# A last batch with a place of its own for its rows, gate weights that stand, and an earlier second layer norm

## The chip, the cores and the metric

The kernel runs on one core of a Trainium2 chip. The metric is the device time of one execution in microseconds. A core has five engines that run their own instruction streams and meet at semaphores: TensorE (PE in the profile), VectorE (DVE), ScalarE (ACT), GpSimd (POOL) and SyncE (SP). SP, ACT and POOL also issue DMA transfers.

## What is computed

One block of a gated cross-attention transformer, for 4 batches of 512 tokens with 256 channels, all float32:

```python
q = layernorm(x)                      # 16 heads of 16, window of 64 tokens on each side
y = window_attention(q, ctx, ctx) @ W_proj.T + b_proj
x = x + tanh(g_xattn) * y
n = layernorm(x)
scores = n @ Wg.T                     # 8 experts
top2, gates = softmax over the two highest scores
x = x + tanh(g_ffn) * sum over the two of gate * (silu(n @ W1.T) * (n @ W2.T)) @ W3.T
```

## The kernel before

The work has two phases. In the first, the batches 0 to 3 go one after the other through attention and then through routing. In the second, the rows of all tokens, sorted by expert in a table in DRAM (`xs`), are read back as 39 tiles of 128 rows, each of which belongs to one expert, and the results are added to `out`.

The order of the first phase is a list of steps (`schedule()`), written out by hand, and every engine walks the same list and does its own share of each step. So a step that is moved in the list moves on every engine. The steps that matter here, for batch b:

- `ln1`, `xn`: the first layer norm. DVE takes statistics, POOL the power -0.5 (the root, into `RS`), DVE writes `XN`. `qturn` turns `XN` on PE; `part1` and `split` cut the result into three bfloat16 parts (`PART`), and DMAs stack them into `QS` and `KS`.
- `smax`: 24 units per batch. PE computes scores in 160-column bands, DVE takes the row maxima (`MX`). `mrow` and `mturn` turn the maxima, and a DMA of ACT's queue puts them as three more rows into `QS`. Only then can `score` (PE, with exp on ACT) and `pv` begin.
- `pturn`, `proj`: the projection, and on DVE the residual into `X`. `ln2`: statistics on DVE, the root on POOL (`RS2`); `xn2`: DVE writes `XN2`.
- `gturn`, `gate`: PE turns `XN2`, ACT or DVE copies it to `TS`, and PE multiplies: the turned tokens are the weights in the array, and the 8 columns of `WG` stream. DVE copies the scores to `SC`.
- `top2`, `ediff`, `rank`, `gates`: the choice of two experts, the place of each row in the table (`POS`; needs counts over all tokens before, on PE), and the gate values.
- `send`: POOL issues one indirect DMA for each 128 tokens and each of the two choices, from `XR` to `xs`: 8 for a batch. `XR` holds the token as two float16 halves (high, low), the destination and the gate.
- `table`: DVE computes which expert each of the 39 tiles has.

The last batch (b = 3) is routed in two halves of two tiles each (`routed`); there the steps carry 0 or 1. Its steps are a list of their own (`last`), mixed with `whigh` and `wlow`, which cut the expert weights into two float16 halves on ACT and DVE. `post(b, v)` says where the steps of the batches 0 to 2 stand among the 16 rounds v of the attention of the next batch. Before, all batches use the one `XR`, so ACT waits for the sends of the batch before (`sent`) before it writes the new rows.

At the start of the second phase, SP, ACT and PE wait for all sends, SP and ACT also for the `pad` rows that fill the last tile of each expert. Then SP reads the first row of a tile into registers, issues the transposing load, and does so four times; PE runs eight matmuls without use (`keep_warm`) and starts with `hidden`, the two hidden products of a tile.

## Time and profile before

| | |
|---|---|
| time, median of 3 runs | 447.45 us (445.59 to 448.74) |
| the profiled execution | 444.46 us, of which the span from the first to the last instruction is 442.1 us |
| instructions | 9844 |
| busy: PE, DVE, ACT, POOL | 361.3, 294.3, 189.6, 131.5 us |
| first `score` of batch 0 | 47.6 us |
| last `pv` of batch 3 | 236.4 us |
| last row of the table landed | 273.3 us |
| second tile of the second phase starts on PE | 280.5 us |

The profile is of one execution. Its times are counted from the start of the span. A row of a timeline has the start, the length, the engine, the line of the kernel and the operation with output<-input; "x4" says that four instructions are merged in it. What stands in brackets is how long the engine was idle before and who released it. A queue is written with a q (SPq, ACTq).

### The profile page before, as it was taken

Reading aid. Unit: us, or ns where it says so; the run is one execution under the profiler, and the core shown is the slowest. Engines: PE = TensorE matmul, PEld = TensorE weight load, DVE = VectorE, ACT = ScalarE, POOL = GpSimd, SP = SyncE. Lnnn points to the kernel's source line nnn. Section 1 sums busy time; section 2 is a strip of 40 time slices with the busy share of each in tenths; the row PEclk is TensorE's granted clock in tenths of the full one; section 3 lists DMA queues with packets and bytes.
Section 4 is the critical chain, followed back from the end, with each engine's and each line's share of the span. In section 5 each row is a group of like instructions: output and inputs, shape, how many; then the busy total and the mean of one; then the engine's idle time right before and its main releaser. Section 6 shows DMA issues by size and latency. Waiting matters only on the chain. (4 is left out here: it accounts for less than half of the span.)

```text
span 442.1 us, 9844 instructions
## 1 busy us (share of the span) xinstructions
PE 361.3 (82%) x3266; PEld 197.9 (45%) x3270; DVE 294.3 (67%) x695; ACT 189.6 (43%) x325; POOL 131.5 (30%) x105
## 2 busy tenths in 40 slices
PE   2768897798857899879788632999999999999980
PEld 1234364465633566436354420355545555544540
DVE  4498689947899679965998689654545545544540
ACT  2000553453633535445987370344444444444430
POOL 1061070001106410150205434023533443433453
PEclk9985899999998998989899755999999999999996
DMA  5995499659316949120336515489898888887663
GB/s 161 245 272 151 139 358 377 152 156 406 109 51 203 272 103 347 49 90 7 137 96 228 202 49 156 83 127 159 138 121 139 146 136 138 134 140 127 118 108 42
DMA packets 101722, 70.35 MB, mean 159 GB/s; under 512 B 72159, under 2 KB 92959, under 8 KB 101535
## 3 DMA queue, kind: packets, MB, share of 16 engines
q1 hardware_dynamic: 87286, 57.37, 48.7%
q0 software_dynamic: 7584, 10.92, 13.8%
q10 hardware_dynamic: 6812, 1.55, 2.4%
q8 instruction: 23, 0.38, 0.3%
q14 instruction: 17, 0.14, 0.1%
HBM read 30.26 MB, written 13.42 MB: 99 GB/s over the span
## 5 line engine op out<-in xcount | busy, mean ns | idle before, releaser
L787 ACT ACTIVATE PR<-PK 128x384 f32<-128x384 f32 (+1 forms) x128 | 66.2, 545 | 81.1 <-PE PK L1302 80.7
L735 POOL DMA_INDIRECT out<-PR,XG x39 | 60.8, 1558 | 104.9 <-DMA out<-PR,XG 65.0
L967 DVE TENSOR_REDUCE MX<-PS 128x3 f32<-128x480 f32 (+1 forms) x84 | 47.8, 598 | 16.1 <-PE PS L1262 15.5
L721 POOL DMA_INDIRECT xs<-XR,POS x32 | 34.7, 1083 | 55.6 <-DVE XR L1139 34.7
L1297 PE MATMUL PK<-CB 128*128 128x384 bf16 (+1 forms) x128 | 47.7, 373 | 3.9 <-DMA QS<-MT 2.3
L849 ACT ACTIVATE VA<-VA 128x512 f16<-128x512 f32 x39 | 24.6, 630 | 57.2 <-DVE VA L1164 57.2
L1302 PE MATMUL PK<-QS,KS 99*128 99x192 bf16 (+1 forms) x256 | 47.5, 268 | 0.0
L1167 DVE TENSOR_TENSOR VA<-VA 128x512 f16<-128x512 f32 x39 | 27.0, 692 | 27.1 <-ACT VA L849 26.5
L1318 PE MATMUL PY<-PR,VA 128*32 128x192 f32 (+1 forms) x512 | 39.3, 374 | 0.7 <-ACT PR L787 0.7
L1302 PEld LDWEIGHTS PK<-QS,KS 99*128 99x128 bf16 x256 | 25.9, 101 | 13.8 <-issue 2.0
L1262 PE MATMUL PS<-KS,QS 96*32 96x160 bf16 (+2 forms) x896 | 31.9, 238 | 0.0
L1031 DVE TENSOR_REDUCE MXW<-W1S 128x1 f32<-128x1024 f32 x24 | 28.5, 1208 | 4.6 <-DMA W1S<-w 4.6
L1164 DVE SCALAR_TENSOR_TENSOR VA<-PT,DOWN,VA 128x512 f32<-128x512 f32 x20 | 15.0, 751 | 23.5 <-PE PT L1383 23.5
L1383 PE MATMUL PT<-W1S,PR 128*128 x120 | 29.2, 379 | 0.4 <-DMA PR<-xs 0.4
L1255 PE MATMUL PS<-CB 128*128 128x96 bf16 (+2 forms) x168 | 22.4, 216 | 8.4 <-DVE MX L967 8.0
L1383 PE MATMUL PT<-KS,PR 128*128 x120 | 29.2, 379 | 0.0
L1164 DVE SCALAR_TENSOR_TENSOR VA<-PS,DOWN,VA 128x512 f32<-128x512 f32 x19 | 14.3, 751 | 21.9 <-PE PS L1383 21.9
L1383 PE MATMUL PS<-W1S,PR 128*128 x114 | 27.7, 379 | 0.5 <-DMA PR<-xs 0.5
L1383 PE MATMUL PS<-KS,PR 128*128 x114 | 27.7, 379 | 0.0
L1204 PE MATMUL PY<-CB 128*128 128x512 bf16 x34 | 13.7, 578 | 15.0 <-DMA xs<-XR,POS 11.6
L843 ACT ACTIVATE VA<-PT,DOWN 128x512 f32<-128x512 f32 x20 | 13.7, 686 | 26.8 <-PE PT L1383 26.8
L1297 PEld LDWEIGHTS PK<-CB 128*128 128x128 bf16 x128 | 12.8, 100 | 22.7 <-ACT PR L787 11.7
(211 smaller groups left out, 653.8 us busy)
## 6 DMA issues: line engine op xcount, KB each, us to landing
W1S<-w SPq DMA_DIRECT2D x24, 512.0 KB, 6.8
QS<-PART SPq DMA_DIRECT2D x42, 128.0 KB, 2.8
KS<-PART SPq DMA_DIRECT2D x36, 128.0 KB, 4.6
PART<-w SPq DMA_DIRECT2D x6, 512.0 KB, 5.3
X<-x SPq DMA_DIRECT2D x4, 512.0 KB, 9.4
W1S<-ctx_t SPq DMA_DIRECT2D x4, 512.0 KB, 6.1
C<-ctx_in SPq DMA_DIRECT2D x4, 512.0 KB, 7.6
C<-w SPq DMA_DIRECT2D x4, 512.0 KB, 4.3
```

The costliest lines, as they stand in the source:

```text
L721: pool.indirect_dma_start(xs[:, :], bass.IndirectOffsetOnAxis(POS[:, t, k:k + 1], 0), XR[:, t, k, :], None).then_inc(sent, 16)
L735: pool.indirect_dma_start(out[:, :], bass.IndirectOffsetOnAxis(XG[:, j, 0:1].bitcast(U32), 0), YO[:, j % 4, :], None, compute_op=ALU.add). ...
L787: nc.scalar.activation(PR[:, n % P_BUFS, 2 * pair:2 * pair + 2, 0:w], PK[pair][:, 0:2 * w].rearrange("p (h q) -> p h q", h=2), ACT.Exp).th ...
L967: nc.vector.tensor_reduce(MX[:, b % 2, t, heads.start:heads.stop:DB], max_bank(i)[0][:, 0:nh * BAND].rearrange("p (h c) -> p h c", h=nh), ...
L1031: nc.vector.tensor_reduce(MXW[:, (i // E + 1) % 3, i % E:i % E + 1], WRAW[:, i % E], AX.X, ALU.max, apply_absolute_value=True).then_inc(w_ ...
L1164: nc.vector.scalar_tensor_tensor(out=HS[:, j % 2, :], in0=P2[j % 2][:, :], scalar=DOWN[:, 1:2], in1=SIL[:, j % 2, :], op0=ALU.mult, op1=AL ...
L1167: nc.vector.tensor_tensor(HH[:, j % 4, 1, :], HS[:, j % 2, :], HH[:, j % 4, 0, :], ALU.subtract).then_inc(f_low, 1)
L1262: last = nc.tensor.matmul(s[QUAD * j:QUAD * (j + 1), h, c0:c1], QS[0:PARTS, b % 2, heads[h], q0:q0 + QUAD], KS[0:PARTS, b % 2, heads[h], l ...
L1297: nc.tensor.matmul(bank_, ident_b, CB[:, C_MT + c0:C_MT + c0 + w].unsqueeze(1).to_broadcast([P, 2, w]), start=True, stop=False, skip_group ...
L1302: last = nc.tensor.matmul(bank_[:, h, :], KS[0:ROWS, b % 2, hh, kt * P:(kt + 1) * P], QS[0:ROWS, b % 2, hh, lo:hi], start=False, stop=(h = ...
L1318: last = nc.tensor.matmul(PY[QUAD * h:QUAD * (h + 1), lo:hi], VA[:, b % 2, kt, heads_of(g)[h], :], PR[:, n % P_BUFS, h, 0:hi - lo], start= ...
L1383: last = nc.tensor.matmul(bank_[:, 0:n], turned[:, s, blk, :], WF[w][:, bass.ds(e * (2 * CHUNK) + t * CHUNK + blk * n, n)], start=(i == 0) ...
```

## The change

1. **Opening.** `ln1` and `xn` of batch 1 stand before the 24 `smax` units of batch 0; before, they stood among them. SP loads the tokens of batch 1 right after the constants.
2. **Gate.** The weights of the gate, padded with zeros to 32 columns, are the stationary operand, and the 128 tokens of a tile stream, one tile to each quarter of the array's columns. The scores come out turned, so ACT copies them to `GX` and PE turns them back (a new step `gback`), after which DVE copies all four tiles at once (in batch 3 two). For the batches 0 to 2 the two gate steps become one, and `gback` stands one round later, ahead of `top2`.
3. **Choice.** One comparison in place of a cast and two comparisons; one product and one sum over both choices, which writes whole numbers directly, in place of four operations and a cast. In batch 3, PE adds up the counts of the tiles before, which DVE did with one to three additions.
4. **A place of its own.** The rows of batch 3 lie in `XRL`, in the part of `X` that the batches 0 to 2 had; the wait is now for their `out` transfer (`x_out`) and no longer for `sent`. The destinations are written ahead (`dests`), the positions have two places (`POS2`). ACT writes the high halves at `xn2`.
5. **Roots ahead of two sends.** The sends of batch 2 for its last tile (2 of 8) are a step `others`, behind the roots of both halves of batch 3.
6. **The second phase.** SP, ACT and PE read their first registers before they wait for the sends. ACT issues its four pad transfers (`pads`) in the list, before it loads the table for silu.

```diff
-             ("stack", 0, 0), ("part1", 1, 0), ("split", 1, 0), ("vcopy", 0)]
+             ("stack", 0, 0), ("ln1", 1), ("xn", 1), ("part1", 1, 0), ("split", 1, 0), ("vcopy", 0)]
     smax = [("smax", 0, u) for u in range(NS * TPB)]
-    steps += smax[0:10] + [("ln1", 1)] + smax[10:16] + [("xn", 1)] + smax[16:]
-    steps += [("mrow", 0), ("mturn", 0), ("qturn", 1), ("part1", 1, 1), ("split", 1, 1), ("stack", 1, 0),
+    steps += smax + [("mrow", 0), ("mturn", 0), ("qturn", 1), ("part1", 1, 1), ("split", 1, 1), ("stack", 1, 0),
...
-    last = ["high", "low", ("yturn", b, NG - 1), ("ynorm", b, NG - 1), ("pturn", b, 0), ("pturn", b, 1), "high", "high", "high",
-            "low", ("proj", b, 0), ("ln2", b, 0), ("proj", b, 1), ("xn2", b, 0), ("ln2", b, 1), ("gturn", b, 0), ("xn2", b, 1),
-            "high", ("gate", b, 0), ("gturn", b, 1), ("top2", b, 0), ("ediff", b, 0), ("rank", b, 0), ("gates", b, 0),
-            ("gate", b, 1), ("send", b, 0), "high", "high", ("scores2", b), ("top2", b, 1), ("ediff", b, 1), ("rank", b, 1),
-            ("gates", b, 1), ("send", b, 1), ("table",)]
+    last = ["high", "low", ("dests",), ("yturn", b, NG - 1), ("ynorm", b, NG - 1), ("pturn", b, 0), ("pturn", b, 1), "high",
+            "high", "high", "low", ("proj", b, 0), ("ln2", b, 0), ("proj", b, 1), "high", ("xn2", b, 0), ("ln2", b, 1),
+            ("others", b - 1, 0), ("gturn", b, 0), ("xn2", b, 1), ("gate", b, 0), ("gback", b, 0), ("gturn", b, 1),
+            ("top2", b, 0), ("ediff", b, 0), ("gates", b, 0), ("rank", b, 0), ("gate", b, 1), ("send", b, 0), "high", "high",
+            ("lows", b, 1), ("gback", b, 1), ("top2", b, 1), ("ediff", b, 1), ("pads",), ("gates", b, 1), ("rank", b, 1),
+            ("send", b, 1), ("table",)]
...
-             [("gate", b, 0), ("gate", b, 1)], [("top2", b, 0)], [("rank", b, 0), ("ediff", b, 0)], [("gates", b, 0), ("send", b, 0)]]
+             [("gate", b, 1)], [("gback", b, 1), ("top2", b, 0)], [("rank", b, 0), ("ediff", b, 0)], [("gates", b, 0), ("send", b, 0)]]
     if b == B - 2:
         at = {1: [("yturn", b, NG - 1), ("ynorm", b, NG - 1)], 2: [("pturn", b, 0)], 3: [("proj", b, 0), ("pturn", b, 1)],
-              4: [("proj", b, 1)], 5: [("ln2", b, 0)], 6: [("xn2", b, 0)], 8: [("gturn", b, 0)], 9: [("gate", b, 0), ("gturn", b, 1)],
-              10: [("gate", b, 1)], 11: [("top2", b, 0)], 12: [("rank", b, 0), ("ediff", b, 0)], 13: [("gates", b, 0), ("send", b, 0)]}
+              4: [("proj", b, 1)], 5: [("ln2", b, 0)], 6: [("xn2", b, 0)], 8: [("gturn", b, 0)], 9: [("gturn", b, 1)],
+              10: [("gate", b, 1)], 11: [("gback", b, 1), ("top2", b, 0)], 12: [("rank", b, 0), ("ediff", b, 0)], 13: [("gates", b, 0), ("send", b, 0)]}
...
-        if step[0] in ("wturn", "wcast", "mturn", "yturn", "pturn", "proj", "gturn", "gate", "rank"):
+        if step[0] in ("wturn", "wcast", "mturn", "yturn", "pturn", "proj", "gturn", "gate", "gback", "rank"):
             pm_use[step] = len(pm_use) + 1
-            by = "ts_ready" if step[0] in ("pturn", "gturn") and by_scalar(step) else "pm_free"
+            by = "ts_ready" if step[0] in ("pturn", "gturn", "gate") and by_scalar(step) else "pm_free"
...
+        XRL = X[:, 0:(B - 1) * TPB, :].rearrange("p t d -> p (t d)")[:, 0:TPB * TOPK * ROW].rearrange(
+            "p (t k r) -> p t k r", t=TPB, k=TOPK)
+        XRH = [[rows[:, :, k, 0:D].bitcast(F16) for k in range(TOPK)] for rows in (XR, XRL)]
+        XRB = XRL[:, :, :, 0:D].bitcast(F16)
...
+        def gate_tiles(step):
+
+            return range(TPB) if step[1] < B - 1 else range(2 * step[2], 2 * step[2] + 2)
...
+            load_x(1)
...
-            sp.wait_ge(table_ready, 1)
-            sp.wait_ge(sent, 16 * NT * TOPK)
-            sp.wait_ge(spare_out, 16 * (1 + E))
...
+            sp.wait_ge(table_ready, 1)
+            first = [row_of(j) for j in range(4)]
+            sp.wait_ge(sent, 16 * NT * TOPK)
+            sp.wait_ge(spare_out, 16 * (1 + E))
             for j in range(4):
-                load(j, row_of(j))
+                load(j, first[j])
...
+                elif kind in ("send", "others"):
+                    b = step[1]
+                    t0, t1, n = routed(b, step[2])
+                    if b == B - 2:
+
+                        t0, t1 = (0, TPB - 1) if kind == "send" else (TPB - 1, TPB)
...
+                if kind == "gate":
+                    n = QUAD * len(gate_tiles(step))
+                    act.wait_ge(pm_full, pm_use[step])
+                    nc.scalar.activation(GX[0:n, :], bank_of(step)[0:n, 0:P], ACT.Copy).then_inc(ts_ready, 1)
...
+                elif kind == "xn2" and step[1] == B - 1:
+                    b, half = step[1:]
+                    t0, t1, _ = routed(b, half)
+                    act.wait_ge(x_out, 16 * (B - 1))
+                    act.wait_ge(xn2_ready, 4 * b + t1)
+                    nc.scalar.activation(XRB[:, t0:t1, :, 0:D], XN2[:, t0:t1, :].unsqueeze(2).to_broadcast(
+                        [P, t1 - t0, TOPK, D]), ACT.Copy, scale=X_SCALE).then_inc(xhigh_ready, 1)
+                elif kind == "pads":
+                    pad_rows(act, range(E // 2, E))
...
-                    chain(nc.vector.tensor_copy(IDF[:, t0:t1, :], I8[:, t0:t1, 0:TOPK]))
-                    iota = CF[:, C_IOTA:C_IOTA + E].unsqueeze(1).to_broadcast([P, nt, E])
-                    for k in range(TOPK):
-                        last = nc.vector.tensor_tensor(
-                            OH[:, k, t0:t1, :], iota, IDF[:, t0:t1, k].unsqueeze(2).to_broadcast([P, nt, E]),
-                            ALU.is_equal)
-                    chain(last)
+
+                    chain(nc.vector.tensor_tensor(
+                        OH[:, :, t0:t1, :], CF[:, C_IOTA:C_IOTA + E].unsqueeze(1).unsqueeze(1).to_broadcast([P, TOPK, nt, E]),
+                        I8[:, t0:t1, 0:TOPK].rearrange("p t k -> p k t").unsqueeze(3).to_broadcast([P, TOPK, nt, E]),
+                        ALU.is_equal))
+                    if b == B - 1:
+                        nc.vector.tensor_tensor(AB[:, t0:t1, :], OH[:, 0, t0:t1, :], OH[:, 1, t0:t1, :],
+                                                ALU.add).then_inc(sel_ready, 1)
+                        continue
...
+                elif kind == "dests":
+                    dve.wait_ge(x_out, 16 * (B - 1))
+                    for k in range(TOPK):
+                        nc.vector.tensor_copy(XRL[:, :, k, D].bitcast(I32),
+                                              CF[:, C_DEST + TPB * (B - 1):C_DEST + TPB * B].bitcast(I32))
...
-                        chain(nc.vector.tensor_tensor(HIT[:, t0:t1, :], OH[:, k, t0:t1, :], SLOT[:, t0:t1, :], ALU.mult))
-                        chain(nc.vector.tensor_reduce(POSF[:, t0:t1, k], HIT[:, t0:t1, :], AX.X, ALU.add))
-                    if b >= 1:
+                    chain(nc.vector.tensor_tensor(HIT[:, :, t0:t1, :], OH[:, :, t0:t1, :],
+                                                  SLOT[:, t0:t1, :].unsqueeze(1).to_broadcast([P, TOPK, nt, E]), ALU.mult))
+                    if 1 <= b < B - 1:
                         dve.wait_ge(sent, 16 * TOPK * TPB * b)
-                    nc.vector.tensor_copy(POS[:, t0:t1, :], POSF[:, t0:t1, :]).then_inc(pos_ready, 1)
+                    with nc.allow_low_precision(reason="whole numbers, of which one is not zero"):
+                        nc.vector.tensor_reduce(POS2[:, b // (B - 1), t0:t1, :].rearrange("p t k -> p k t"),
+                                                HIT[:, :, t0:t1, :], AX.X, ALU.add).then_inc(pos_ready, 1)
...
+                elif kind == "gate":
+                    if step == ("gate", 0, 1):
+                        pe.wait_ge(gate_padded, 1)
+                    turn = ("gturn", step[1], step[2])
+                    pe.wait_ge(ts_ready if by_scalar(turn) else pm_free, freed[turn])
+
+                    for blk in range(DB):
+                        for n, t in enumerate(gate_tiles(step)):
+                            turned = ts_of(("gate", step[1], t // 2))[:, t % 2, blk, :]
+                            last = nc.tensor.matmul(bank_of(step)[QUAD * n:QUAD * (n + 1), 0:P], WG[:, blk, :], turned,
+                                                    start=(blk == 0), stop=(blk == DB - 1), skip_group_check=True)
+                    last.then_inc(pm_full, 1)
+                elif kind == "gback":
+                    n = QUAD * len(gate_tiles(step))
+                    pe.wait_ge(ts_ready, freed[("gate",) + step[1:]])
+                    nc.tensor.transpose(bank_of(step)[:, 2 * P:2 * P + n], GX[0:n, :], ident[0:n, 0:n]).then_inc(pm_full, 1)
+                elif kind == "rank" and step[1] == B - 1:
+                    t0, t1, n = routed(*step[1:])
+                    bank_, nt = bank_of(step), t1 - t0
+                    pe.wait_ge(sel_ready, n)
+
+                    ahead = [(AC[:, TPB, :], 0)] + [(AB[:, t, :], max(0, t + 1 - t0)) for t in range(t1)]
+                    for i, (chosen, first) in enumerate(ahead):
+                        if i == t0 + 1:
+                            pe.wait_ge(sel_ready, n + 1)
+                            nc.tensor.matmul(bank_[:, 0:nt * E], CB[:, C_UP:C_UP + P],
+                                             AB[:, t0:t1, :].rearrange("p t e -> p (t e)"),
+                                             start=False, stop=False, skip_group_check=True)
+                        last = nc.tensor.matmul(bank_[:, first * E:(nt + 1) * E].rearrange("p (t e) -> p t e", e=E),
+                                                CB[:, C_ONE:C_ONE + P],
+                                                chosen.unsqueeze(1).to_broadcast([P, nt + 1 - first, E]),
+                                                start=(i == 0), stop=(i == t1), skip_group_check=True)
...
+            first = [expert(j) for j in range(3)]
             pe.wait_ge(sent, 16 * NT * TOPK)
             keep_warm(8)
             pe.wait_ge(w_low, SPLIT_ORDER.index((2, E // 2)))
-            first = [expert(j) for j in range(3)]
```

DVE at the opening, from the middle of the `smax` units before. Here `ST`, `MV`, `VE`, `RS` and `XN` are the layer norm of batch 1, `MX` the maxima of batch 0:

```order
L967 TENSOR_REDUCE MX<-PS 128x2
L967 TENSOR_REDUCE MX<-PS 128x3
L928 BN_STATS ST<-X 128x6 x4
L931 BN_AGGR MV<-ST 128x2 x4
L933 TENSOR_SCALAR VE<-MV 128x4
L967 TENSOR_REDUCE MX<-PT 128x3
L967 TENSOR_REDUCE MX<-PT 128x2
L967 TENSOR_REDUCE MX<-PS 128x3 x2
L967 TENSOR_REDUCE MX<-PT 128x2
L967 TENSOR_REDUCE MX<-PT 128x3
L937 TENSOR_SCALAR RS<-RS 128x4
L941 TENSOR_SCALAR XN<-X,MV,RS 128x256 x4
```

and after:

```order
L982 CAST PART<-RES 128x1024
L984 TENSOR_TENSOR PART<-RES,PART 128x1024
L951 BN_STATS ST<-X 128x6 x4
L954 BN_AGGR MV<-ST 128x2 x4
L956 TENSOR_SCALAR VE<-MV 128x4
L960 TENSOR_SCALAR RS<-RS 128x4
L964 TENSOR_SCALAR XN<-X,MV,RS 128x256 x4
L990 TENSOR_REDUCE MX<-PS 128x3 x2
L990 TENSOR_REDUCE MX<-PT 128x2
L990 TENSOR_REDUCE MX<-PT 128x3
L990 TENSOR_REDUCE MX<-PS 128x3
```

The five rows of the layer norm have left the stretch of maxima and stand ahead of it.

POOL at the end of the first phase, before. `XR,POS` are the sends of batch 2 (8) and of batch 3 (8), `RS` on 128x2 the roots of the two halves of batch 3:

```order
L706 DMA out<-X 128x4x256
L711 COPY XR<-XR 128x4x256
L721 DMA xs<-XR,POS 18304x258 x8
L704 TENSOR_TENSOR RS<-VE,HALF 128x2 x2
L721 DMA xs<-XR,POS 18304x258 x8
L735 DMA out<-PR,XG 3072x256
```

and after, where `X,POS` are the rows of batch 3 in their new place:

```order
L715 TENSOR_TENSOR RS<-VE,HALF 128x4
L717 DMA out<-X 128x4x256
L722 COPY XR<-XR 128x4x256
L735 DMA xs<-XR,POS 18304x258 x6
L715 TENSOR_TENSOR RS<-VE,HALF 128x2 x2
L735 DMA xs<-XR,POS 18304x258 x2
L735 DMA xs<-X,POS 18304x258 x8
L749 DMA out<-PR,XG 3072x256
```

Two of the eight sends of batch 2 now follow the roots.

PE at the routing of batch 3, from the gate of half 0, before (`WG` is the gate's weights, `TS` and `RES` the turned tokens, `AB` and `AC` the chosen experts and their counts):

```order
L1204 MATMUL PK<-CB 128x512 x8
L1346 MATMUL PK<-CF,XN 128x128 x4
L1358 MATMUL PM<-WG,TS 128x8 x4
L1346 MATMUL PK<-CF,XN 128x128 x4
L1204 MATMUL PS<-CB 128x512 x3
L1367 MATMUL PT<-AB,CB 128x16
L1370 MATMUL PT<-AC,CB 128x16
L1373 MATMUL PT<-AC,CB 128x8
L1358 MATMUL PY<-WG,RES 128x8 x4
```

and after:

```order
L1236 MATMUL PK<-CB 128x512 x8
L1378 MATMUL PK<-CF,XN 128x128 x4
L1401 MATMUL PM<-TS,WG 32x128 x4
L1407 MATMUL PM<-CF,GX 128x64
L1378 MATMUL PK<-CF,XN 128x128 x4
L1236 MATMUL PS<-CB 128x512 x3
L1420 MATMUL PT<-AC,CB 128x24
L1417 MATMUL PT<-AB,CB 128x16
L1420 MATMUL PT<-AB,CB 128x16
L1420 MATMUL PT<-AB,CB 128x8
L1401 MATMUL PY<-RES,WG 32x128 x4
L1407 MATMUL PY<-CF,GX 128x64
```

The turning of half 1 now stands behind the gate's way back of half 0, and the rank has more and smaller products, all of which but one group can run ahead.

## Rows read from the trace of the kernel before

**Rows 1.** The page, part 4: the chain that ended last, by engine.
```profile
PE 33%; DMA 3%; issue 1%; POOL 1%; POOLq 1%; SPq 1%; DVE 0%
```

**Rows 2.** Windows: length, busy (instructions) of PE, PEld, DVE, ACT, POOL, PEclk, DMA share, GB/s.
```profile
7.50:10.30 2.80, 1.93 (x9) 1.70 (x10) 2.75 (x6) 1.06 (x1) 0.00 (x0) 1.00 0.10 28
...
22.40:41.00 18.60, 14.47 (x304) 7.43 (x304) 16.90 (x37) 1.26 (x2) 8.98 (x6) 0.73 0.98 247
...
114.00:140.00 26.00, 18.96 (x252) 11.13 (x252) 22.65 (x73) 12.51 (x23) 6.38 (x6) 0.93 0.27 80
...
249.00:259.00 10.00, 6.95 (x29) 5.44 (x30) 8.11 (x40) 6.29 (x8) 0.69 (x1) 0.51 0.08 27
281.00:430.00 149.00, 147.79 (x760) 74.05 (x759) 75.37 (x154) 64.42 (x115) 56.10 (x36) 1.00 0.80 132
```

**Rows 3.** Timeline of DVE, 23 to 42 us: start, us, work, count, [idle before <-releaser].
```profile
23.14 1.22 DVE L967 TENSOR_REDUCE MX<-PS 128x3 f32<-128x480 f32 x2 [7.16 <-PE PS L1262]
...
28.29 1.39 DVE L928 BATCH_NORM_STATS2 ST<-X 128x6 f32<-128x256 f32 x4
...
35.81 1.73 DVE L941 TENSOR_SCALAR XN<-X,MV,RS 128x256 f32<-128x256 f32 x4
...
40.63 1.15 DVE L967 TENSOR_REDUCE MX<-PT 128x3 f32<-128x480 f32 x2
```

**Rows 4.** Timeline of PE and of ACT's queue, 33 to 48 us.
```profile
33.47 0.34 PE L1255 MATMUL PT<-CB 128*128 128x128 bf16 x2 [3.85 <-DVE MX L967]
...
43.91 1.33 ACTq L778 DMA_DIRECT2D QS<-MT  x1
...
47.58 0.46 PE L1297 MATMUL PK<-CB 128*128 128x384 bf16 x1 [0.54 <-DMA QS<-MT]
```

**Rows 5.** Timeline of PE, 116 to 121 us.
```profile
116.37 1.04 PE L1358 MATMUL PT<-WG,C 128*128 128x8 f32 x8
...
120.64 1.60 PE L1229 MATMUL PT<-CF,XN 128*128 128x128 f32 x8 [1.41 <-DVE XN L941]
```

**Rows 6.** Timeline of POOL, 216 to 266 us.
```profile
216.16 0.85 POOL L706 DMA_DIRECT2D out<-X  x1
...
244.54 0.97 POOL L721 DMA_INDIRECT xs<-XR,POS  x1 [0.30 <-issue]
...
248.08 0.74 POOL L704 TENSOR_TENSOR RS<-VE,HALF 128x2 f32<-128x2 f32 x1
...
259.21 1.32 POOL L721 DMA_INDIRECT xs<-XR,POS  x1 [7.62 <-DVE XR L1139]
...
265.35 1.06 POOL L721 DMA_INDIRECT xs<-XR,POS  x1 [1.01 <-issue]
```

**Rows 7.** Timeline of DVE, 248 to 265 us.
```profile
248.94 0.73 DVE L1026 TENSOR_SCALAR XN<-X,MV,RS 128x256 f32<-128x256 f32 x2 [3.14 <-POOL RS L704]
...
253.66 0.17 DVE L1095 COPY SC<-PM 128x16 f32<-128x16 f32 x1
...
258.19 0.24 DVE L1139 COPY XR<-CF 128x2 int32<-128x2 int32 x2
...
264.34 0.24 DVE L1139 COPY XR<-CF 128x2 int32<-128x2 int32 x2
```

**Rows 8.** The chain in order of time, 268 to 284 us: start, us, what.
```profile
269.24 4.09 DMA xs<-XR,POS
...
274.08 1.33 SPq L631
...
276.13 4.26 DMA PR<-xs
...
280.51 2.76 PE PS L1383 x12
```

**Rows 9.** Timeline of PE at the end of the wait for the sends.
```profile
273.46 3.40 PE L1204 MATMUL PY<-CB 128*128 128x512 bf16 x8 [11.61 <-DMA xs<-XR,POS]
277.27 1.47 PE L1383 MATMUL PT<-W1S,PR 128*128 x6 [0.41 <-DMA PR<-xs]
```

102 lines of the change are left out of this document (47 added, 55 removed).

## The prediction

> **What bounds the kernel now.** I read the chain that ended last first. A third of it is PE's, almost nothing is another engine's [rows 1], and its pieces lie in the second phase, one tile after the other, back to 280.5 us. The window from 281 to 430 us shows why: PE is busy 147.8 of 149 us at the full clock [rows 2]. The change touches nothing in there, so whatever it does must move the start of that phase, and it moves the end by as much. Ahead of it the chain is one line of waits: the second tile waits for its load, which starts at 276.1 us; that load for SP, which begins after the last send has landed (269.24 + 4.09 = 273.3 us) [rows 8]; the last send for POOL's queue; POOL for DVE's gates and positions. The first phase before that is a hand-made order in which PE and DVE wait for each other in turn, so I read it by timeline, at the places that the change touches.
>
> **Opening.** DVE is idle for 7.16 us ahead of the first maximum at 23.14 us [rows 3]. Ten maxima then take 28.29 - 23.14 = 5.15 us, 0.515 each, so 24 would take 12.4 us; with the layer norm of batch 1 among them they last until 40.63 + 1.15 = 41.8 us, that is 18.6 us [rows 3]. So the layer norm costs the maxima 6.2 us here. That includes PE's wait of 3.85 us [rows 4], after which its clock stands at the lower level (0.73 of full on average over 22.4 to 41 us [rows 2]). In its new place the layer norm takes about 1.4 us for the statistics, 1.7 us for `XN` [rows 3], and about 2.3 us for the small operations and POOL's root between them (the same steps of batch 0 take as long; my estimate): 5.4 us in a hole of 7.16. It costs nothing there as long as the tokens of batch 1 have landed at 16 us. Their load is 0.5 MB; the DMA engines are nearly idle from 7.5 to 10.3 us (0.10 busy), and at the 247 GB/s or so that this kernel's busy stretches reach [rows 2] they need 2.1 us. Fully hidden it costs 0, fully in the way of the stacks 2.1 us; I take 0.2.
>
> What is late next is the bias transfer into `QS`: issued at 43.91 us on ACT's queue, waited for by PE at 47.58 us [rows 4], in a time without other transfers. Issued 6 us earlier it runs beside the stacks of batch 1, since the DMA engines are 0.98 busy over 22.4 to 41 us [rows 2]. The transfer lasts 3.7 us alone; in company I allow 0 to 3 us more and take none of it for the sum, because DVE's own chain (maxima, turning, split of batch 1, layer norm of batch 2) does not pass through that transfer and is what PE waits for in the rounds that follow. So the opening gives 6.2 - 0.2 = **6.0 us**, bounds 3 and 6.5. The Trainium skill (DMA: Bandwidth & Descriptors, "Issuing engines are not separate DMA queues") says that transfers of different engines run on the same 16 DMA engines and interleave. By that rule the small bias transfer would share with the stacks instead of waiting for their end, and the loss would be in the lower half of my 0 to 3 us; no row of before shows this transfer in company.
>
> **Batches 0 to 2 in the middle.** DVE is the busier engine where these batches are routed (22.65 of 26 us in the window from 114 us [rows 2]). Each batch loses six small DVE operations: one `SC` copy, one cast, one comparison, one product, one sum, the cast of `POS`. The `SC` copy has 0.17 us [rows 7], and with the step to the next such an operation is 0.2, so 6 x 0.2 = 1.2 us per batch, 3.6 us for three. PE loses 2 x 1.04 us of gate [rows 5] and gets a shorter product (not shown before; between 0.4 and 1.04 us) and a small turning. ACT gets a copy of 128 columns, at most the 0.6 us that its 512-column copies take. Against it stands one new wait: `qturn` of batch 3 must now wait for the `SC` copy of batch 0, which `gback` has moved a round later, behind two maxima. PE waits 1.41 us there today, for `XN` [rows 5]; I expect about 1 us more, and behind it queue the scores of the next round and ACT's exp, of which DVE's own queue hides half. So -0.5 us. Since DVE is not the last to arrive everywhere, I count little more than two thirds of 3.6 and take off the 0.5: **2.0 us**, bounds -1 (the new waits of PE for ACT outweigh it) and 4.
>
> **The last batch.** POOL's root of half 0 starts at 248.08 us, right behind the eighth send; the sixth ends at 244.54 + 0.97 = 245.51 us [rows 6]. DVE idles 3.14 us for the root [rows 7]. With two sends behind the roots it starts 2.5 us earlier; the statistics it needs are written before DVE falls idle at 248.94 - 3.14 = 245.8 us, so next to nothing else holds it. The `dests` copies (two, as the 0.24 us pair in [rows 7]) lie ahead of `ynorm` on DVE and take back 0.2. The two sends themselves (1.27 us apart) fill POOL after the second root, when it is idle until 259.21 us [rows 6].
>
> From there to the first send of batch 3: DVE's `SC` copy is at 253.66 us, 4.7 us after `XN2` [rows 7]. PE's clock is at the lower of its two levels there (0.51 over 249 to 259 us [rows 2]), and I leave it so. The gate's new way (shorter product, copy on ACT, turning) would keep the 4.7 us, but on ACT the copy `GX` stands behind the rows of half 1, which wait for `XN2` of half 1; I get 251.65 us for `SC`, 2.0 earlier rather than 2.5. Between `SC` and the end of the gates at 258.43 us DVE runs 27 instructions in 4.77 us [rows 7]; 17 are left. Ten fewer at 0.18 us is 1.8 us. But the gates now come first and wait for ACT's exp, which stands behind the copy of half 1's turned tokens: 0.4 us back. So the first send starts 2.0 + 1.8 - 0.4 = 3.4 us earlier, at 255.8 us.
>
> The sends of half 1 start at 265.35 us, 1 us after the fourth send of half 0 ended, because DVE's gates end at 264.58 us [rows 6, 7]. In the new order DVE reaches them at about 259.5 us, before POOL has issued the first four (255.8 + 5.1 = 260.9), so the gap shrinks from 1.0 to 0.3 us: 0.7 more. The last send then lands 4.1 us earlier, at 269.2 us. POOL's queue of eight sends is now what ends last, and DVE has 1.4 us to spare.
>
> **The start of the second phase.** After the last landing SP needs 0.75 us to its first load and 2.05 us from one load to the next, of which the issue itself is 1.33 us; the rest is reading registers [rows 8]. Read ahead, the second load starts 0.7 + 0.65 = 1.35 us earlier: 269.2 + 1.45 + 4.26 = 274.9 us landed. But the eight `keep_warm` products take 3.40 us from the landing of the sends [rows 9], and the first tile twice the 1.4 us or so of its first product, so the second tile starts at 269.3 + 3.4 + 2.8 = 275.5 us, not 274.9. Against 280.51 us [rows 8] the last batch and the start together give **5.0 us**, bounds 3 and 6. The pads go out at 259 us on ACT, as soon as DVE has the ends, and are done before the sends.
>
> **Sum.** 6.0 + 2.0 + 5.0 = 13.0 us. The profiled execution took 444.46 us, so it would take 431.5 us. It lies 3.0 us below the median of the runs shown; against that median the time is **434.5 us**, 2.9% faster.
>
> **Rivals.**
> 1. The opening is gained and given back: the transfers of expert weights bound the middle, or the bias transfer is late by its full 3 us and more. For it: the DMA engines are 0.98 busy in the opening [rows 2]. Against it: from 41 us on they idle, and those loads are issued behind steps that move too. Then only 7 to 9 us remain: about 439.5 us.
> 2. The tail does not shrink: POOL's eight sends are slower beside the new traffic, or ACT's in-order copies hold the scores. Against it: two sends stand 0.97 + 0.30 = 1.27 us apart in [rows 6], and that is what the sum uses. That leaves 1 to 2 us of the 5: 438 us.
> 3. The middle gives more, as DVE's operations and PE's gate both count in full: 431.5 us.
> 4. Slower than before: the place of the last rows is free only when `out` of batch 2 has been written, and `dests` waits for that on DVE ahead of `ynorm`, with projection, routing and sends behind it. Each microsecond that the transfer lands after 238.9 us (where DVE came to `ynorm`) is lost; beyond 13 us, from 252 us on, the kernel is slower than before: 449 us if it lands at 253.5. Against it: the transfer is issued at 216.16 us [rows 6], 22 us earlier; a transfer of that size needs 2.1 us at 247 GB/s.
>
> **How the numbers follow.** Forecast 0.68; rival 1 0.13, rival 2 0.07, rival 3 0.10, rival 4 0.02. The bounds of the three terms, not all at one end, make 430 to 439 us; with rival 1 the range is 430 to 440.5 us and leaves out less than 2 in 10. A measurement tells about 1% (4.5 us) from no change. Faster by over 1% (below 443.0): 0.93; within 1%: 0.05; slower: 0.02.
>
> **What would show it.** Right: `BN` statistics of batch 1 on DVE at about 16 us, 24 maxima without a gap ending at 35.6 us, first `score` at 41.5 us, last `pv` at 228.4 us (236.4 - 8); from there to the root of half 0 9.2 us, to the first send of `X` rows 19.4 us; eight sends without a gap of 1 us; second tile at 267.5 us; span 429 us. Wrong: a first `score` later than 44 us, a wait of DVE for the weights that has grown by what the opening gained, PE idle ahead of `qturn` of batch 3 for over 3 us, or a clock of PE below full in the second phase.

## The result: 1.3% faster, less than half of the gain forecast

The changed kernel takes 440.64 us (439.16 to 443.94, 4 runs) where the kernel before takes 446.52 (444.62 to 448.74, 4 runs): ratio 0.9872 (0.9839 to 0.9906), 5.9 us by the medians. Forecast were 434.5 us. The profiled execution took 440.45 us with a span of 438.3 (before: 444.46 and 442.1), 4.0 us less instead of 13.0. In all comparisons of this document the ratio leaves out executions that ran over 1.5% above the fastest of their kernel, and the median keeps them.

**The tail came as forecast.** The timeline of POOL in the changed kernel:

```profile
243.89 0.96 POOL L735 DMA_INDIRECT xs<-XR,POS  x1 [0.30 <-issue]
245.85 0.73 POOL L715 TENSOR_TENSOR RS<-VE,HALF 128x2 f32<-128x2 f32 x1 [1.00 <-DVE VE L1043]
...
249.52 1.03 POOL L735 DMA_INDIRECT xs<-XR,POS  x1 [0.17 <-issue]
...
255.78 1.16 POOL L735 DMA_INDIRECT xs<-X,POS  x1 [3.88 <-DVE POS L1191]
...
264.83 1.50 POOL L735 DMA_INDIRECT xs<-X,POS  x1 [0.30 <-issue]
```

And its chain in order of time:

```profile
264.83 4.38 DMA xs<-X,POS
...
269.26 3.59 PE PY L1236 x8
...
276.68 2.59 PE PS L1447 x12
```

The last `pv` ends at 237.57 us. From there the root comes after 8.3 us (forecast 9.2; 11.7 before [rows 6]) and the first send of `X` rows after 18.2 (forecast 19.4). Eight sends follow without a gap, and the second tile (276.52 us on PE's timeline) comes after 38.95 us instead of 44.15 [rows 8]: 5.2 us won, forecast 5.0. It holds beyond this execution: from the last `pv` to the second tile it takes 37.1 to 39.3 us in the fourteen profiles with the new tail, and 42.6 to 44.5 in the four with the old one.

The number came out by two errors that cancel, though. The first send is 1.2 us earlier than forecast, counted from the last `pv`. From the last landing (269.21 us) to the second tile it then takes 7.3 us and not 6.3:

```profile
272.64 2.74 PE L1447 MATMUL PT<-W1S,PR 128*128 x6
```

The first half of the first tile, priced at 1.4 us, took 2.74 us at the lower clock (0.53 over 272.6 to 275.4 us). In the kernel before, PE waited 0.41 us for this load and the same products took 1.47 us [rows 9].

**What was forecast ahead of the tail did not come.** The last `pv` was to end 8.0 us earlier and ends 1.2 us later (236.36 before). The `YR` of `ynorm`, one per group of heads, is a landmark; eight of the sixteen show where:

```
YR of ynorm, us    before   changed   difference
batch 0, first      59.65    56.65     -3.0
batch 0, second     73.03    71.50     -1.5
batch 1, first     110.44   108.67     -1.8
batch 1, second    126.34   126.56     +0.2
batch 2, first     165.86   165.83      0.0
batch 3, first     211.44   210.15     -1.3
batch 3, third     233.54   233.06     -0.5
batch 3, fourth    238.78   239.41     +0.6
```

**First loss, before 57 us.** DVE's timeline of the changed kernel:

```profile
16.46 1.40 DVE L951 BATCH_NORM_STATS2 ST<-X 128x6 f32<-128x256 f32 x4
...
19.81 1.72 DVE L964 TENSOR_SCALAR XN<-X,MV,RS 128x256 f32<-128x256 f32 x4
24.67 1.22 DVE L990 TENSOR_REDUCE MX<-PS 128x3 f32<-128x480 f32 x2 [3.14 <-PE PS L1294]
...
36.41 1.04 DVE L990 TENSOR_REDUCE MX<-PT 128x3 f32<-128x480 f32 x2
```

The layer norm of batch 1 fits where it was put, and the 24 maxima take 12.8 us (forecast 12.4). But they begin at 24.67, not at 23.14 [rows 3]. SP now issues the load of `X(1)` at 3.17 us, and the transfers ahead of the stacks last longer (DMA share 0.57 over 7.5 to 10.3 us, 0.10 before [rows 2]):

```profile
3.17 0.43 SPq L519 DMA_DIRECT2D X<-x  x1
```

ACT's first copy of the turned context, in the changed kernel and in the kernel before, tells why:

```profile
8.85 1.06 ACT L779 ACTIVATE PART<-W1S 128x1024 bf16<-128x1024 f32 x1 [6.83 <-DMA W1S<-ctx_t]
```

```profile
7.66 1.06 ACT L761 ACTIVATE PART<-W1S 128x1024 bf16<-128x1024 f32 x1 [5.63 <-DMA W1S<-ctx_t]
```

The load of `X(1)` runs beside the turned context of batch 0 (`ctx_t`), whose landing is 1.2 us later. The copy stands at 8.5 to 9.8 us in all nine profiles with this early load and at 7.5 to 8.1 in the ten others. In the sum that load stood with 0.2 us, because I looked at the idle DMA engines from 7.5 us on and not at what was still under way before. Behind the maxima come ACT's queue and PE:

```profile
39.37 1.33 ACTq L796 DMA_DIRECT2D QS<-MT  x1
```

```profile
43.46 0.50 PE L1329 MATMUL PK<-CB 128*128 128x384 bf16 x1 [1.77 <-DMA QS<-MT]
...
45.70 0.63 PE L1329 MATMUL PK<-CB 128*128 128x512 bf16 x1
```

The bias transfer is waited for 4.1 us after its issue, against 3.7 alone [rows 4]. In the other twelve profiles with the new opening whose maxima end before 40 us it took 3.7 to 5.7 us, 4.3 in the middle. The clock stays at its lower level behind this wait until about 50 us (0.51 over 46 to 50 us); behind the same wait of the kernel before it is 0.93 over 47.5 to 50 us and then 1.00. So of the 4.3 us that the end of the maxima is ahead (37.45 for 41.78 us), 3.0 are left at the first `YR`.

**Second loss, 57 to 71 us.** PE in the kernel before, then in the changed one:

```profile
69.59 0.26 PE L1255 MATMUL PS<-CB 128*128 128x64 bf16 x2 [2.27 <-DVE MX L967]
...
70.03 0.39 PE L1297 MATMUL PK<-CB 128*128 128x512 bf16 x1
```

```profile
66.59 0.26 PE L1287 MATMUL PS<-CB 128*128 128x64 bf16 x2 [2.27 <-DVE MX L990]
...
67.03 0.61 PE L1329 MATMUL PK<-CB 128*128 128x512 bf16 x1
...
68.75 0.61 PE L1329 MATMUL PK<-CB 128*128 128x512 bf16 x1
```

The order and the wait are the same, 2.27 us for DVE's maximum. Behind it the same product takes 0.39 us in one trace and 0.61 in the other: the granted clock fell to its lower level (0.63 on average over 66 to 70 us, 1.00 over 66 to 74 us before). DVE, which had been the one waited for, now waits for PE, and 1.5 us of the opening are gone.

**Third loss, 109 to 127 us.** PE and DVE of the changed kernel around `qturn` of batch 3:

```profile
116.74 0.33 PE L1407 MATMUL PT<-CF,GX 128*128 128x128 f32 x1
121.19 1.54 PE L1261 MATMUL PT<-CF,XN 128*128 128x128 f32 x8 [4.12 <-DVE SC L1117]
122.52 0.63 PE L1329 MATMUL PK<-CB 128*128 128x512 bf16 x1
```

```profile
117.95 0.17 DVE L960 TENSOR_SCALAR RS<-RS 128x4 f32<-128x4 f32 x1 [2.13 <-POOL RS L685]
118.16 1.71 DVE L964 TENSOR_SCALAR XN<-X,MV,RS 128x256 f32<-128x256 f32 x4
119.79 1.04 DVE L990 TENSOR_REDUCE MX<-PS 128x3 f32<-128x480 f32 x2
120.75 0.18 DVE L1117 COPY SC<-PT 128x32 f32<-128x32 f32 x1
```

The turned scores are ready at 117.07 us. Their copy, now a step of the next round, stands on DVE behind `XN` of batch 3, and `XN` behind 2.13 us of idle time for POOL's root. So PE waits 4.12 us where it waited 1.41 [rows 5], and behind that its clock is at the lower level (0.58 over 121 to 125 us, 1.00 before) and ACT's first exp comes after 5.25 us of idling.

**Fourth loss, 221 to 239 us.** PE at `rank` of batch 2, changed and before:

```profile
229.20 0.21 PE L1431 MATMUL PM<-AB,CB 128*128 128x32 bf16 x1 [3.09 <-DVE AC L1147]
...
230.11 0.63 PE L1329 MATMUL PK<-CB 128*128 128x512 bf16 x1
```

```profile
230.10 0.19 PE L1367 MATMUL PM<-AB,CB 128*128 128x32 bf16 x1 [1.99 <-DVE AC L1125]
...
230.62 0.38 PE L1297 MATMUL PK<-CB 128*128 128x512 bf16 x1
```

DVE's selection ends 0.9 us earlier, but PE, whose gate takes 0.6 us in place of two times about 1.04 [rows 5], is there 2 us earlier and waits 3.09 us; then five microseconds at half clock (0.50 over 229 to 234 us, 1.00 before) take it from 0.9 us ahead to 1.2 us behind at the last `pv`. The changed kernel's windows (columns as in [rows 2]):

```profile
7.50:10.30 2.80, 1.99 (x9) 1.68 (x10) 2.23 (x6) 1.07 (x2) 0.00 (x0) 1.00 0.57 200
22.40:41.00 18.60, 15.56 (x323) 8.66 (x322) 13.65 (x29) 1.43 (x3) 8.01 (x5) 0.96 0.88 230
114.00:140.00 26.00, 15.72 (x215) 9.09 (x204) 20.72 (x61) 10.69 (x22) 6.71 (x6) 0.91 0.26 76
...
277.00:430.00 153.00, 149.14 (x767) 74.64 (x765) 76.50 (x156) 64.88 (x116) 58.37 (x38) 1.00 0.78 130
```

DVE did get its relief in the middle (20.7 of 26 us busy, 22.65 before) and PE too (15.7, 18.96 before). By the waits above, both turned into idle time.

### The profile page after: what moved, and what is told of

Read it like the earlier page. It is cut to its first block, busy times and chain, and to the rows that moved or that the text cites. A ratio compares the mean times of both kernels' runs of the same rounds, so it can differ in the third digit from the quotient of the medians.

```text
span 438.3 us, 9830 instructions
## 1 busy us (share of the span) xinstructions
PE 360.9 (82%) x3278; PEld 194.4 (44%) x3279; DVE 289.6 (66%) x660; ACT 191.1 (44%) x330; POOL 131.3 (30%) x106
## 4 chain that ended last, share of the span: by engine, by line
PE 55%; DVE 23%; DMA 10%; issue 3%; SPq 3%; ACT 2%; POOL 2%; POOLq 1%; ACTq 0%; DVEq 0%
PE PT L1447 12%; PE PS L1447 11%; DVE MX L990 7%; PE PK L1329 4%; PE PY L1458 4%; PE PM L1458 4%; PE PK L1334 3%; DVE MXW L1054 3%; PE PY L1350 3%; PE PS L1294 2%; DMA VA<-w 2%; SPq L498 2%; PE PY L1460 2%; PE PM L1460 2%; DMA QS<-MT 2%
## 5 line engine op out<-in xcount | busy, mean ns | idle before, releaser
L1329 PE MATMUL PK<-CB 128*128 128x384 bf16 (+1 forms) x128 | 50.6, 396 | 5.5 <-DMA QS<-MT 2.8
L1334 PE MATMUL PK<-QS,KS 99*128 99x192 bf16 (+1 forms) x256 | 50.5, 282 | 0.0
L735 POOL DMA_INDIRECT xs<-XR,POS x24 | 26.2, 1092 | 44.0 <-DVE XR L1170 37.7
L1334 PEld LDWEIGHTS PK<-QS,KS 99*128 99x128 bf16 x256 | 27.1, 106 | 16.0 <-issue 5.3
L1447 PE MATMUL PT<-W1S,PR 128*128 x120 | 30.4, 392 | 0.0
L1236 PE MATMUL PY<-CB 128*128 128x512 bf16 x35 | 14.9, 607 | 14.9 <-DMA xs<-X,POS 11.0
```

The lines of the kernel that those rows point to most:

```text
L1329: nc.tensor.matmul(bank_, ident_b, CB[:, C_MT + c0:C_MT + c0 + w].unsqueeze(1).to_broadcast([P, 2, w]), start=True, stop=False, skip_group ...
L1334: last = nc.tensor.matmul(bank_[:, h, :], KS[0:ROWS, b % 2, hh, kt * P:(kt + 1) * P], QS[0:ROWS, b % 2, hh, lo:hi], start=False, stop=(h = ...
L1447: last = nc.tensor.matmul(bank_[:, 0:n], turned[:, s, blk, :], WF[w][:, bass.ds(e * (2 * CHUNK) + t * CHUNK + blk * n, n)], start=(i == 0) ...
```

## The experiments

The theory is that the gain forecast is there, and PE's waits for DVE eat it twice, once as waits and once through the clock behind them. Rivals: it is eaten by order alone; or the opening and the middle were never worth the 8 us. All comparisons, each with the kernel before on its own chip (two kernels that were timed on different chips are compared by their ratios):

```
kernel                                       median us   ratio to before (95%)
opening alone                                 443.89     0.9939 (0.9909 to 0.9969)
changed                                       440.64     0.9872 (0.9839 to 0.9906)
changed, three waits filled                   433.89     0.9732 (0.9699 to 0.9765)
  the same again, beside the old opening      432.82     0.9690 (0.9664 to 0.9717)
  first wait filled only                      439.25     0.9831 (0.9788 to 0.9875)
  other two filled only                       435.82     0.9750 (0.9703 to 0.9797)
before, three waits filled                    444.77     0.9920 (0.9888 to 0.9952)
opening alone, filled                         442.58     0.9876 (0.9817 to 0.9934)
changed, old opening, filled                  437.65     0.9767 (0.9698 to 0.9836)
  the same again                              438.59     0.9821 (0.9783 to 0.9859)
changed, copy of SC early                     437.38     0.9784 (0.9746 to 0.9823)
changed, X(1) late                            439.16     0.9794 (0.9747 to 0.9842)
changed, filled, all 8 sends first            439.53     0.9858 (0.9810 to 0.9906)
changed, all three edits                      432.55     0.9679 (0.9612 to 0.9746)
  the same again                              431.74     0.9650 (0.9616 to 0.9683)
  and again                                   431.33     0.9646 (0.9606 to 0.9685)
  with eight more waits filled                433.69     0.9718 (0.9668 to 0.9768)
  with 7 products ahead of the maxima         432.49     0.9685 (0.9641 to 0.9729)
```

### The opening alone

```
-             ("stack", 0, 0), ("part1", 1, 0), ("split", 1, 0), ("vcopy", 0)]
+             ("stack", 0, 0), ("ln1", 1), ("xn", 1), ("part1", 1, 0), ("split", 1, 0), ("vcopy", 0)]
...
-    steps += smax[0:10] + [("ln1", 1)] + smax[10:16] + [("xn", 1)] + smax[16:]
-    steps += [("mrow", 0), ...
+    steps += smax + [("mrow", 0), ...
```

> The kernel before with the opening of the change alone: layer norm of batch 1 ahead of the maxima, load of X(1) early; nothing else. Theory (opening gained, later eaten up by PE's clock): maxima of batch 0 end at about 37.5 us as in the changed kernel (24 maxima, first at 24.7), and of these 4.3 us less than half is left behind 70 us; time 443.5 to 445.5 us against 446.5 of before, the ynorm of round 9 of batch 0 earlier by about 1.5 us. Rival (the opening is worth its full 6.0 us by itself and the change's middle steps lose it): last pv earlier by 4 us or more, time 440.5 to 442. Rival 2 (worth nothing behind the first 130 us, because the weights' transfers or the rounds' own pace set it): 446 to 447.

2.7 us (1.4 to 4.1) by the ratio, as the theory had it; the median of 443.9 us lies in its band too. At the last `pv` it is 1.1 us behind the kernel before, so the rival is out. In its trace the `YR` of 59.65 us is 2.5 us earlier, that of 73.03 us 1.1: the product behind the wait of 2.28 us at 67.11 us takes 0.61 us, as in the changed kernel. Between 222 and 233 us it loses 1.6 us more, again at the lower clock.

### PE's waits filled

```
+            filled = {("smax", 1, 11): 9, ("qturn", 3): 16, ("rank", B - 2, 0): 12}
...
+                if step in filled:
+                    pe.wait_ge(pm_free, last_use[0])
+                    keep_warm(filled[step], PM)
```

> The changed kernel with 9, 16 and 12 products that are used by nobody (512 columns each, into the free bank PM) put ahead of the three places where PE waits for DVE: the smax unit 11 of batch 1 (wait 2.27 us), qturn of batch 3 (4.12 us) and rank of batch 2 (3.09 us). They change no order and no wait. Theory (the waits cost twice, once as waits and again since the granted clock falls behind them): the clock stays at 1.00 over 66 to 70, 122 to 125 and 229 to 234 us, and the kernel is faster by about 1.5 + 0.9 + 1.9 = 4.3 us, 436 to 438 us. Rival (only the order of the engines counts, the clock is hidden by other waits): 440 to 441.5 us, with the clock at 1.00 there. Rival 2 (the clock falls elsewhere instead, or PE's waits were longer without need and the products are in the way): 441 us or more.

12.0 us faster than before instead of 5.7. By the two timings of this kernel, 6 to 8 us come from products that nobody reads, more than the 4.3 us expected. PE's timeline of this kernel at the second and third place (one record of the 16 and one of the 12 products are missing):

```profile
113.93 3.40 PE L1236 MATMUL PM<-CB 128*128 128x512 bf16 x15
118.04 1.06 PE L1265 MATMUL PT<-CF,XN 128*128 128x128 f32 x8 [0.71 <-DVE SC L1117]
118.94 0.38 PE L1333 MATMUL PK<-CB 128*128 128x512 bf16 x1
...
220.22 2.54 PE L1236 MATMUL PM<-CB 128*128 128x512 bf16 x11 [0.16 <-issue]
222.59 0.18 PE L1435 MATMUL PM<-AB,CB 128*128 128x32 bf16 x1
...
222.89 0.38 PE L1338 MATMUL PK<-QS,KS 99*128 99x256 bf16 x2
```

The waits are as long as before the edit (3.40 + 0.71 = 4.1 us of products and rest), and what follows runs at 0.38 us instead of 0.63. The clock is 1.00 over 64 to 70, 118 to 125 and 222 to 227 us. Its `YR` stand 5.0 us ahead of before from batch 0 on and 8.0 us ahead at the end of batch 3 (the last `pv` 7.5 us): in this execution (430.15 us, the fastest of six) the forecast of 8.0 us for the opening and the middle is what the trace shows, as 5.0 and 3.0 and not as 6.0 and 2.0. The two parts apart:

> The changed kernel with products ahead of the smax unit 11 of batch 1 alone (9 of them, wait 2.27 us). Theory (the clock drop behind this wait took 1.5 us of the opening's gain, and nothing else): the ynorm that lost 1.5 us between 57 and 71 us keeps them, and of that 1 to 2 us reach the end: 438.5 to 439.5 us by the median of 440.6. Rival (all three waits matter only together, or the round order of batch 1 eats it): 440 to 441 us.

> The changed kernel with products in the two waits that the change itself lengthened: 16 ahead of qturn of batch 3 (1.41 us before, 4.12 after) and 12 ahead of rank of batch 2 (1.99 before, 3.09 after). Theory (these two are where the change's own gain was lost, about 5 of the 6.7 us that the three bring): 435 to 436.5 us. Rival (the first wait is the one that counts): 439 us or more.

0.4% and 1.2% less than the changed kernel, about 1.8 and 5.4 us; together 7.2, against 6.2 and 8.1 of the two timings with all three. Both expectations hold. The interval is 2.5 us on either side of each, so the 1.8 us are not clear of noise, and the 5.4 us, for the two waits that the change itself lengthened, are. The profiles show what the products do: with the first wait filled alone, the clock is 1.00 over 64 to 70 us and 0.60 over 118 to 126 us; with the other two filled, it is 0.63 and 1.00.

### The same products in the kernel before, and the parts at a steady clock

Here `qturn` of batch 3 gets 5 and `rank` 8 products, since the waits are shorter.

> The kernel before with unused products in the same three waits of PE that cost the changed kernel its clock: 9 ahead of the smax unit 11 of batch 1 (wait 2.27 us), 5 ahead of qturn of batch 3 (1.41 us), 8 ahead of rank of batch 2 (1.99 us). The clock was at 1.00 behind all three in the profile of before. Theory (the drops belong to the longer waits that the change makes and to where they fall): at most 1 us faster in the profile, median 444 to 446 us. Rival (before loses as much to its clock in most executions, and the products help it as much as they help the changed kernel, about 6.7 us): 438 to 441 us; then the change by itself is worth little more than its 1.3% at any clock.

3.6 us (2.1 to 5.0) faster by the ratio: between theory and rival. (Its median of 444.8 us lies in the theory's band, but the kernel before took 447.8 us beside it, not 446.5.) So the kernel before loses to its clock too, half as much. With the products on both sides the change is worth 0.9920 - 0.9732 = 1.9% and, by the second timing, 2.3%: 8.4 and 10.3 us, each with 2 us on either side, not 5.7 and not 13.

> The opening of the change alone (443.9 us without the products), with the same 9, 5 and 8 products. Theory (the opening is worth 4.3 us at the maxima and the clock took more than half of it later): 3.5 to 4.5 us faster than the kernel before with the products, and its gain at the ynorm of 73 us stays 3 to 4.5 us. Rival (the opening's gain is absorbed by order, not by the clock): within 2 us of the kernel before with the products.

> The changed kernel with the old opening (layer norm of batch 1 among the maxima, X(1) loaded after the stacks) and the 9, 16 and 12 products. Theory: it lacks the 4 us or so of the opening, so it takes about 438 us against 433.9 of the changed kernel with products. Rival (all the gain lies in the middle and the last batch): 434 to 435.5 us.

The first stands beside the kernel before with its products: 0.44% (2.0 us) for the opening, with an interval of 3 us on either side, which tells nothing between theory and rival. In the profiles it is ahead of that kernel by 3.3 us at the second `YR` and by 2.7 at the last. The second, with the old opening, stands 0.35% (1.6 us) above the changed kernel with its products, with 3.4 us on either side; its median fits the theory's 438 us. The old opening was therefore timed once more with the new one on its chip:

> The changed kernel with the old opening and the 9, 16 and 12 products, timed on the same chip as the next one, from which it differs by the opening alone. Its ratio to the kernel before minus that of the next is what the opening is worth at the end. Theory (the opening's 4.3 us at the maxima shrink to about half over the executions, since the bias transfer lands 0.3 to 2 us later beside the stacks and PE's clock is at the lower level for longer in most of them): 2 to 3 us slower than the next. Rival (the opening is worth its full 4.3 us and more, and the earlier difference came from two chips): 4 to 6 us slower. Rival 2 (it is worth nothing at the end): within 1 us.

> The changed kernel with the 9, 16 and 12 products and its own opening, beside the one with the old opening: 2 to 3 us faster than that by the theory, 4 to 6 by the rival. Ratio to the kernel before 0.973 as on the other chip.

0.9821 - 0.9690 = 1.3%, 5.8 us, with 2 us on either side: here the rival holds, and the 6.0 us forecast lie inside this interval. Four comparisons put the opening at 2.7, 2.0, 1.6 and 5.8 us; weighted by their intervals 3.2 us, about half of the 6.0 forecast. The last stands apart from the first by more than its interval, and whether the opening is worth more beside the new middle than beside the old is not shown. The rest of the change, against the kernel before with products, gives 1.5% and 1.0% (6.8 and 4.4 us), where 7.0 were forecast.

### Where the SC copy stands, and when X(1) is loaded

```
-           {6: ["ln1"], 7: ["xn"], 8: ["kpart1", "qturn"],
+           {6: ["ln1"], 8: ["kpart1", "qturn"],
...
+            if (b, v) == (1, 8):
+                steps.insert(steps.index(("gback", 0, 1)) + 1, ("xn", 3))
```

> The changed kernel with one step moved: XN of batch 3 goes behind the two maxima of its round and behind the SC copy of batch 0 instead of ahead of them. DVE then fills its wait of 2.13 us for POOL's root with these three, and qturn of batch 3 waits for XN alone. Theory (the wait of 4.12 us ahead of qturn(3), of which the new order of gback makes about 2.5, is the price of the change in the middle): PE waits about 1.7 us there instead of 4.1, the clock stays up behind it, the ynorm that stood at 126.56 stands at 124 to 124.5, and the kernel takes 438 to 439.5 us. Rival (what is gained there is lost until the end of batch 3 against the weights' transfers or by another clock drop): the ynorm at 124 to 124.5, but the last pv within 0.7 us of 237.6, 440 to 441.5 us. Rival 2: the wait stays, since XN is late: 440.6 us.

437.4 us, better than expected, and by the ratios 3.9 us faster than the changed kernel, with 2.3 on either side. DVE now does the two maxima and the copy while it would wait for the root, and PE waits 1.80 us for `XN`, not 4.12 for `SC`. The stretch from the first to the second `YR` of batch 1 shrinks from 17.89 to 16.05 us. The rest of what was expected of the trace did not come: behind this wait a 128x512 product still takes 0.63 us, and as the maxima of this execution (442.25 us) end only at 42.2 us, its `YR` stands at 127.57 us.

```
             sp.dma_start(CB[:, :].bitcast(I32), cstb[:, :]).then_inc(cb_in, 16)
+            sp.wait_ge(ct_in[0], 16)
             load_x(1)
```

> The changed kernel with one wait more on SP: the load of X(1) is issued only when the turned context of batch 0 has landed. Theory (the load beside it made that transfer land 1.2 us later): ACT's first PART copy at about 7.7 us instead of 8.85, first maximum at about 23.2 instead of 24.67, maxima end at 36 instead of 37.45; the statistics of batch 1 still at about 16.5 us. If the gain of 1.4 us is kept to the end: 439.2 us; if the clock or the waits of the middle eat it, as they did the 4.3 us: 440 to 441 us. Rival (X(1) now runs beside the stacks of batch 0 and delays them as much): first maximum within 0.4 us of 24.67.

ACT's first copy is at 7.77 us again and the statistics are still at 15.78. But the first maximum stands at 24.33, 0.3 us earlier and not 1.4: of the 1.1 us that the context's landing gained, 0.7 are lost at the stacks, for which PE now waits 2.23 us and beside which `X(1)` is loaded. The rival holds in this profile. In the four other profiles with the late load and no further edit ahead of the maxima, the first one stands at 23.5 to 25.2 us, against 24.3 to 25.4 in the nine with the early load: about 0.5 us on average. The median of all six executions is 1.5 us below that of the changed kernel and the ratio, 0.9794, 3.5 us; they spread over 11 us (435.15 to 446.24), so what this edit brings by itself stays open.

> The changed kernel with all three edits: X(1) loaded after the turned context of batch 0 (alone: 439.2 us), XN of batch 3 behind the SC copy of batch 0 (alone: 437.4 us), and products in PE's waits (alone: 433.9 us; here 9, 6 and 12, since the second wait is shorter). Theory (the opening's 1.4 us are kept at a steady clock, and the wait of 4.1 us shrinks by 2.4): 430.5 to 432 us. Rival (the products had already bought back what the early copy gives, and the 1.4 us are lost by the bias transfer): 433 to 434.5 us.

PE's timeline of the kernel with all three edits at `qturn` of batch 3:

```profile
115.69 0.81 PE L1239 MATMUL PM<-CB 128*128 128x512 bf16 x3
117.01 1.59 PE L1268 MATMUL PT<-CF,XN 128*128 128x128 f32 x8 [0.51 <-DVE XN L967]
118.43 0.38 PE L1336 MATMUL PK<-CB 128*128 128x512 bf16 x1
```

From the first to the second `YR` of batch 1 it takes 14.65 us; with the products alone 16.38, in the changed kernel 17.89, before 15.90. Its median, 432.55 us, lies between the bands of theory and rival, and its interval of 0.7% tells nothing between them; it was timed again.

> The same with X(1) loaded after the turned context of batch 0 and XN of batch 3 behind the SC copy of batch 0, in five rounds. Theory: 1 to 1.5 us faster than the one with the new opening, ratio 0.968 to 0.970. Rival (the products had bought back all that the two edits give): the same within 0.5 us.

1.1 us by the medians, 1.8 by the ratios, with 1.9 on either side: this agrees with the theory's 1 to 1.5 us and does not exclude the rival (the ratio, 0.9650, came out below its band). All timings together, weighted by their intervals, give 0.965 for this version and 0.971 for the one with the products alone, 2.4 us with 1.4 on either side. Timed three times, it is 3.2 to 3.5% faster than the kernel before and by the ratios 2.0 to 2.3% faster than the changed one.

### The sends moved back

```
-                        t0, t1 = (0, TPB - 1) if kind == "send" else (TPB - 1, TPB)
+                        t0, t1 = (0, TPB) if kind == "send" else (TPB, TPB)
```

> The changed kernel with the 9, 16 and 12 products (433.9 us), but all eight sends of batch 2 issued ahead of the roots of the last batch, as before the change. Theory (the root waits behind the eighth send, 2.5 us later, and everything up to the last send stands in line behind it): first send of X rows 2 to 2.5 us later counted from the last pv, time 436 to 436.4 us. Rival (POOL's queue and DVE have slack behind the root, so it costs under 1 us): 434 to 434.9 us.

POOL's timeline of this kernel, whose last `pv` ends at 232.76 us:

```profile
243.07 0.97 POOL L735 DMA_INDIRECT xs<-XR,POS  x1 [0.31 <-issue]
244.06 0.75 POOL L715 TENSOR_TENSOR RS<-VE,HALF 128x2 f32<-128x2 f32 x1
...
254.28 1.05 POOL L735 DMA_INDIRECT xs<-X,POS  x1 [6.71 <-issue]
...
264.39 2.09 POOL L735 DMA_INDIRECT xs<-X,POS  x1 [0.30 <-issue]
```

Counted from the last `pv`, the root comes after 11.3 us (8.7 with the sends behind the roots), the first send after 21.5 (18.0), the second tile after 42.1 (37.5). The order of two sends is worth 4.6 us in the trace, twice what I expected, and by the ratios 5.6 and 7.5 us against the two timings of the kernel that it changes, each with 2.6 on either side. 2.6 of the 4.6 is the root. Another 0.9 comes from PE, whose wait for `XN2` grows from 0.72 to 3.27 us, after which four transposes take 1.05 us instead of 0.65 and eight gate products 1.07 instead of 0.63. The rest lies inside the eight sends, of which the fifth takes 1.17 and the seventh 1.91 us instead of 0.96; the pads are under way then, but that they are the reason is not shown.

### More waits filled

> The fastest kernel so far (all three edits, 432.6 us) with products in eight more waits of PE: score 0 of batch 0 (4), the four mturn (4, 6, 8, 8), smax units 12 and 22 of batch 2 (6, 7), gturn of batch 2 (8). Theory (every wait of 1.4 us or more is a chance of a clock drop, and executions differ by which drops they have): mean clock above 0.945 in all executions, spread between them smaller, time 429.5 to 431.5 us. Rival (the drops that cost are already gone; the products delay PE where its wait is shorter than in the profile): 432.5 us or more.

The mean clock is 0.938 to 0.957 (0.928 to 0.952 without these products), the time did not fall (0.9718 against 0.9646 to 0.9679), and the spread did not shrink (430.88 to 438.83 us). The rival holds. Why is only argued: a product in a wait that costs no clock can still delay what follows it.

> The version with all three edits, with seven more products ahead of the first maximum, put behind PE's wait for side 0's stacks of batch 0. Theory (what the opening is worth varies because the 17 products ahead of the stacks end 0.6 to 3.2 us before side 1's stacks have landed, and behind the long ends of this wait the clock falls during the maxima and takes the whole 4 us): PE waits under 1.5 us ahead of the first maximum, the clock is 1.00 over 24 to 32 us, the last maximum at 36 us, no execution at a lower clock that is 2 us above the others, median 430 to 431.5 us. Rival (the products end later than the stacks and the first maximum comes 0.5 to 1 us late, or the drop in the maxima has another cause): 431.5 us or more, with the same spread of 4 to 6 us.

> The version with all three edits, unchanged, on the same chip as a measure for the one before: 432 us, with one or two of six executions 2 to 4 us above the others.

PE does not wait any more ahead of the first maximum, the clock is 1.00 over 24 to 32 us and the last maximum at 36.12 us; yet its ratio is 0.4% above that of the same kernel without the edit, inside the intervals, and its spread is no smaller (429.59 to 436.77 us, 430.03 to 434.84 without). The clock did what was expected, but the time did not: the first maximum stands at 24.39 us and in the kernel beside it at 23.49, which is the rival's 0.5 to 1 us. The rival holds. In two profiles with the new opening the clock was 0.71 and 0.62 over 24 to 32 us and the last maximum came at 41 us. What makes it fall there in some executions stays open.

## Why the prediction was wrong

The step that failed is the middle of the sum: it was to give 2.0 us and cost 4.2 in the profile. The opening was mis-sized beside it, 6.0 us forecast for 3.0 in the profile. In the profiled execution the parts are -3.0 to the first `YR`, +4.2 from there to the last `pv`, -5.2 from there to the second tile and +0.2 behind it, together the 3.8 us of the span.

- **Opening, forecast -6.0.** Measured about -3.2 over four comparisons; in the profiles with the new opening whose maxima end before 40 us the `YR` of 59.65 us comes 1.6 to 5.0 us earlier. The mechanism (maxima without a gap) was right. Mis-sized was the load of `X(1)`: forecast 0.2 us, measured 1.5 us at the first maximum, and moving it by a wait saves 0.3 of that in its own profile and about 0.5 over five, since it then runs beside the stacks. The bias transfer lost 0 to 2 us, inside the 0 to 3 that I allowed and did not count. The Trainium skill (DMA: Bandwidth & Descriptors, "Issuing engines are not separate DMA queues") says that transfers started by different engines interleave on the same 16 DMA engines, which had put the loss into the lower half. Twelve of the thirteen profiles agree (3.7 to 4.7 us against 3.7 alone), and the thirteenth, 5.7 us, lies above that half. What the sum left out is the clock behind this transfer and behind the next wait: with a clock of 0.97 and 1.00 there, the kernel with the three waits filled is 5.0 us ahead at the first and at the second `YR`, the changed kernel 3.0 and 1.5.
- **Middle, forecast -2.0, bounds -1 to 4 of gain.** In the changed kernel's profile it is +4.2 (from -3.0 at the first `YR` to +1.2 at the last `pv`), or +3.6 to the last `YR`: this step failed, its sign and its bounds. The six operations did leave DVE. What I priced at 0.5 us, the wait ahead of `qturn` of batch 3, grew by 2.7 us, since I put the copy behind two maxima and overlooked that `XN` and its idle time for POOL's root come first; both rows stand in the order of steps. And I had given waits no second price: behind this one, behind `rank` and behind an unchanged one of 2.27 us the clock fell. With the waits filled the middle gives 3.0 and 0.6 us in the two profiles of the changed kernel and 2.6 and 0.7 in the two with the old opening: 1.7 on average, near the 2.0 forecast, though four profiles that differ this much do not size it.
- **Last batch, forecast -5.0.** -5.2 in the profile. The root, sized at 2.5 us, measures 2.6. There is no gap between the sends, and POOL's queue is what ends last, as forecast. That the number fits so well is luck in part: 1.2 us won on the way to the first send pay for 1.0 us lost at the first tile, whose first products ran at the lower clock.
- **The base.** I summed from a profile whose three waits had kept the full clock. Its mean clock was 0.925; seventeen executions of the kernel before, timed beside the first experiments, had 0.901 to 0.925. So the kernel before usually pays some of this price too (its products in the waits brought 3.6 us); this may be why the change won 5.9 us by the medians and 4.0 by the profiles.
- **Rivals.** The number came out near rival 1 (439.5 us, "gained and given back"), at the upper end of the range, by another mechanism than that rival's: DVE's wait for the weights is 4.3 us, 4.6 before. Rival 2 is out, since the tail shrank, and rival 3, since the middle lost. Rival 4 is out: the two `dests` copies start at 239.26 us without a wait. Of my own signs of being wrong one came true, PE idle ahead of `qturn` of batch 3 for over 3 us, and a second in part: PE's clock is below full in the first tile of the second phase (0.53 over 272.6 to 275.4 us) and 1.00 from 277 us on.

Shown by experiments: that filling the three waits is worth 6 to 8 us in the changed kernel and 3.6 before, and keeps the clock up behind them; that the early copy shortens the stretch of batch 1; what two sends cost ahead of the root. Argued only: how much of the fill's effect is each single drop, since which waits drop the clock differs from profile to profile. Not tested: the new gate and the new choice of experts by themselves, without the other parts of the change.

## What to carry to other kernels

Here the microseconds taken from the busier engine arrived in full only where the engine that waits for it kept its clock. Before counting such a gain, list the waits of TensorE that get longer, read the granted clock behind each, and price the products that follow at both levels. A step moved by a round goes behind everything that its engine does in between, including the idle time ahead of an earlier step that waits for a third engine: write out the queue with its waits, not only its operations. When two parts of a change fight through the clock, time them with the waits filled as well; here that turned 1.3% into 2.7 to 3.1%, of which the kernel before gets 0.8 by the same means, and with one step and one load moved into 3.2 to 3.5%.

## What the runs showed of the hardware

- The same wait, at the same place, does not always cost the same. 2.27 us of idling ahead of the `smax` unit left 0.39 us for a 128x512 product in one kernel and 0.61 in another. Over the profiles in which the waits are not filled: behind this one the clock was at the lower level in 4 of 6, behind the one ahead of `rank` of batch 2 (1.90 to 3.09 us) in 2 of 6, the two being the longest, behind 4.12 to 4.17 us ahead of `qturn` of batch 3 in 3 of 3, and behind 1.41 us there in none of 2. The Trainium skill (TensorE: Matmul & The Clock Gate, "What's actually happening") says that the array's clock follows how busy it has been and that the moment of a change varies from run to run; these traces agree: of six waits of 2.27 us at this place, four dropped it.
- Executions of one kernel differ by their mean granted clock. Over twelve executions of the opening alone 0.01 more of clock went with 1.8 us less (correlation 0.83), over six of the filled kernel with 2.7 us (0.94). The tie is not always so close: over the other six of the filled kernel it was 1.3 us (0.47), over seventeen of the kernel before 1.2 us (0.59). A change of 1% in this kernel is therefore seen only over several executions, or by landmarks in the traces.
- A half-megabyte load put beside other loads did not vanish into idle DMA time at either place: 1.2 us on the context's landing, or 0.7 us on the stacks in the one profile where it was followed.
